# Expert tiles in another order, and zeros written behind each expert's end instead of over whole regions

## The chip, the cores and the metric

The kernel runs on one core of a Trainium2 chip. The metric is device time in microseconds (us). The kernel before was timed in 3 runs; lower is better.

## The reference

Two layer kinds (`L0`, `L1`) act on `x` of 8 x 256 = 2048 tokens with 256 features, in six steps:

```python
x = x + 0.5 * _L0_ffn_ref(_layernorm(x, axis=-1), ...)   # 8 experts, 176 hidden, 2 of them per token
x = x + _L0_attn_ref(_layernorm(x, axis=-1), ...)        # a gated recurrence over 256 steps
x = x + 0.5 * _L0_ffn_ref(_layernorm(x, axis=-1), ...)
x = x + 0.5 * _L1_ffn_ref(_layernorm(x, axis=-1), ...)   # 16 experts, 128 hidden, 2 of them per token
x = x + _L1_attn_ref(_layernorm(x, axis=-1), ...)        # softmax attention
x = x + 0.5 * _L1_ffn_ref(_layernorm(x, axis=-1), ...)
```

A feed-forward step scores the experts per token, takes the best two, computes `silu(x @ w1[e]) * (x @ w3[e]) @ w2[e]` for those two, weighs and adds them, and adds a shared expert that every token passes.

## The kernel before, in words

**Stages.** The six steps are the stages `f0`, `h`, `f0`, `f1`, `a`, `f1`, called here stages 0 to 5. Each engine has its own program, written out by hand for all six; semaphores with counts tie them together, and the order on an engine is the order of its code.

**A mixture stage** (0, 2, 3, 5). The tokens are 16 tiles of 128 in four groups. The front normalises them, computes the router's scores and the shared expert's first products (`L1145`). DVE picks two experts per token and gives each pair (token, choice) a slot in a DRAM array `slot_rows`: expert `e` owns the region of 2176 rows from row `e * SPACE`, and its rows lie there without gaps, `n_e` of them. POOL writes the rows to their slots by 32 indirect DMAs (`scatter`, `L664`), 8 per group, the fifth of the last group only when PE has begun the shared expert's second product (`down`, `L1173`).

**The tiles.** The experts' rows are worked on in `TILES` tiles of 128 rows, a number fixed at build: `FULL` tiles (28 in f0, 24 in f1) hold 128 rows of one expert, listed at run time, and `E` (8 or 16) *split* tiles hold two halves of 64 rows: one listed at run time, and one *fixed*, which is that of expert `e` for split tile `FULL + e`. Before the change the fixed half is the first 64 rows of the expert (in f1: the first behind the expert's share of the first `FIRST` = 8 tiles, which are listed before the last group is placed). Full tiles begin behind it (`past_first`, `moved_past`), then come the listed halves. The last half or tile of an expert can reach past its end, and what lies there must be finite, since PE transposes whole tiles by a product with the identity.

**Where those rows become finite.** In stage 0 SP reads the 8 ends from `f_end` (`L557`), writes 128 rows of zeros behind each (`L561`, semaphore `filled`) and waits for that ahead of the first tile. At the end of stage 0 it writes zeros over all 16 regions, 16 DMAs of 2312 KB (`L641`, semaphores `regions_zero`), and POOL waits for the low eight ahead of its first scatter of stage 2, for the high eight ahead of that of stage 3.

**SP's program for the tiles** (`load_rows`, `L564` to `L601`) loads tile `j` into `xs[j % 8]`. The register loads are `L568` (starts of tiles; a `TENSOR_LOAD` of as many registers as there are starts), the load of a full tile is `L595`, the two of a split tile `L599` (fixed half) and `L600` (listed half). Ahead of tile `j >= 8` it waits for PE's transposes of tile `j - 8` (`r_xT_psum`), and at `j % 4 == 0` for the rows' destinations that DVE works out from the tiles (`dest`, `L1978`):

```python
if j >= R:
    sp.wait_ge(*s["r_xT_psum"](j - R + (2 - j % 2 if m.PAIRED else 1)))
    if j % 4 == 0:
        sp.wait_ge(*s["dest"]((j - R) // 4 + 1))
```

So the loads go out in bursts of four. In f0 SP also loads the last 48 rows of some experts' `w2` (`load_rest`, `L613`, `L617`). PE turns the tiles at `L1376` (f0, two at a time), `L1254` (f1's full tiles, two transposes each, three tiles ahead of their product; the last full tile's step turns two, tiles 26 and 27, back to back) and `L1281` (f1's others).

**The lists.** DVE's `tile_lists` and `copy_lists` (`L1904` to `L1949`) make the starts and experts of the tiles; `experts` lets PE go on to `down` (`L1173`).

Of the kernel before, what the change touches and what calls it, by code (L numbers as in the profile page):

```python
# [13 lines left out]
P = 128  # L14
# [7 lines left out]
R = 8  # L22
# [67 lines left out]
def macaron_kernel(nc, a, out):  # L90

    ctx = ExitStack()
    with ctx:
# [19 lines left out]
        past_first = sb("past_first", [P, MAXE])  # L113
# [105 lines left out]
        f_moved = c(2, MAXE)  # L219
# [130 lines left out]
        regions_zero = [sem("low_regions_zero"), sem("high_regions_zero")]  # L350
# [28 lines left out]
        def stage(number, kind, prev):  # L379
# [12 lines left out]
            if mixes:  # L392
# [5 lines left out]
                if prev is None:  # L398
                    totals |= dict(ends=1, filled=16 * m.E)
# [128 lines left out]
        def _(sp):  # L528
# [9 lines left out]
            load_x(1)  # L538
            sp.wait_ge(routers_set, len(LAYERS))
# [9 lines left out]
            for n, s in enumerate(stages):  # L549
# [5 lines left out]
                if s["prev"] is None:  # L555
                    sp.wait_ge(*s["ends"](1))
                    _, ends = nc.values_load_multi_w_load_instructions(  # L557
                        f_end[0:1, 0:E], engines=(mybir.EngineType.SP,), min_val=0, max_val=E * SPACE - P,
                        skip_runtime_bounds_check_because="an expert has at most as many rows as there are tokens")
                    for e in range(E):  # L560
                        sp.dma_start(x_rows[bass.ds(ends[e], P), :], zeros[:, :]).then_inc(s["filled"].sem, 16)  # L561
# [13 lines left out]
                def load_rows(j):  # L575
# [80 lines left out]
        def _(pool):  # L656
# [57 lines left out]
            for n, s in enumerate(stages):  # L714
# [1735 lines left out]
```

## Time and profile before

| | |
|---|---|
| median of 3 runs | 794.21 us (793.47 to 795.93) |
| profiled execution, its own time | 796.67 us |
| its span, first to last instruction | 794.6 us |
| mean granted TensorE clock | 0.953 |
| busy: PE, DVE, ACT, POOL | 89%, 57%, 49%, 37% |
| DMA: packets, bytes | 102202, 137.19 MB |
| of it 16 clears of 2312 KB | L641, at the end of stage 0 |

Times of the trace are microseconds from the span's start. An engine's idle time is put down to what ended it. SPq rows are DMA issues on SP's queue: the time there is the issue alone, and the landing comes later. The stages' tile phases lie about at 73 to 160, 307 to 395, 454 to 527 and 694 to 767 us.

### The profile page before, as it was taken

How to read it: one execution, taken by the hardware profiler on the slowest of the kernel's cores; microseconds unless marked ns; L12 is line 12 of the kernel's file. 1: busy time of each engine (PE TensorE's matmuls, PEld its weight loads, DVE VectorE, ACT ScalarE, POOL GpSimd, SP SyncE). 2: the span in 40 equal slices, each digit the busy share in tenths (PEclk: the TensorE clock that was granted, in tenths of full speed). 3: DMA queues.
4: the chain of work that ended last, by engine and by line, in shares of the span. 5: the costliest groups of instructions: out<-in, count | busy, mean ns of one | idle time of the engine just before them, and what ended most of it. 6: DMA issues, size and time to landing. Idle time of an engine off the chain costs nothing. (4 is left out here: it accounts for less than half of the span.)

```text
span 794.6 us, 14310 instructions
## 1 busy us (share of the span) xinstructions
PE 708.9 (89%) x4174; PEld 459.7 (58%) x4174; DVE 450.1 (57%) x1792; ACT 389.4 (49%) x955; POOL 294.2 (37%) x312
## 2 busy tenths in 40 slices
PE   5998999989999997999977699998899988789991
PEld 3446666464455455666453378656677765468651
DVE  5562333359866561333369743338997866563338
ACT  3831444324545711434246446535788877446530
POOL 0473244412212571343506745550011132655550
PEclk9999999999999998999985999999999998899996
DMA  8944344369999993444287355525000011345529
GB/s 286 327 162 127 91 144 125 101 229 352 351 351 351 352 352 108 122 137 123 86 309 318 130 160 169 159 95 192 1 1 1 1 57 37 116 157 169 155 87 316
DMA packets 102202, 137.19 MB, mean 173 GB/s; under 512 B 12240, under 2 KB 91152, under 8 KB 101520
## 3 DMA queue, kind: packets, MB, share of 16 engines
q1 hardware_dynamic: 88688, 98.52, 39.8%
q0 software_dynamic: 13440, 37.77, 13.2%
q8 instruction: 36, 0.59, 0.3%
q14 instruction: 38, 0.31, 0.1%
HBM read 57.41 MB, written 78.84 MB: 171 GB/s over the span
## 5 line engine op out<-in xcount | busy, mean ns | idle before, releaser
L664 POOL DMA_INDIRECT f_result_rows<-arena x152 | 146.3, 962 | 186.1 <-ACT arena L858 167.0
L664 POOL DMA_INDIRECT slot_rows<-XN,slots x128 | 124.3, 971 | 139.8 <-DVE slots L1861 77.4
L1145 PE MATMUL bank<-XT,f_s 128*128 128x512 f32 (+1 forms) x256 | 124.3, 634 | 0.5 <-DMA f_s<-in_f_s 0.5
L1387 PE MATMUL bank<-w,arena 128*128 (+1 forms) x352 | 97.7, 480 | 0.0
L851 ACT ACTIVATE arena<-bank 128x128 f32<-128x128 f32 (+1 forms) x152 | 45.0, 296 | 98.2 <-PE bank L1387 57.9
L858 ACT ACTIVATE arena<-bank 128x256 f32<-128x256 f32 x152 | 54.5, 383 | 61.4 <-PE bank L1416 46.7
L1302 PE MATMUL bank<-w,arena 128*64 (+1 forms) x448 | 81.9, 386 | 0.1
L1145 PEld LDWEIGHTS bank<-XT,f_s 128*128 128x128 f32 (+1 forms) x256 | 48.5, 198 | 57.4 <-issue 56.6
L1387 PEld LDWEIGHTS bank<-w,arena 128*128 128x128 f32 (+1 forms) x352 | 50.5, 175 | 29.0 <-issue 9.8
L2147 DVE TENSOR_TENSOR arena<-arena,bank 128x176 f32<-128x176 f32 (+2 forms) x108 | 26.6, 274 | 70.2 <-ACT arena L851 69.0
L1302 PEld LDWEIGHTS bank<-w,arena 128*64 128x64 f32 (+1 forms) x448 | 53.0, 161 | 13.9 <-issue 1.6
L1173 PE MATMUL bank<-f_s,arena 128*128 128x256 f32 (+1 forms) x256 | 57.8, 381 | 2.4 <-DVE arena L1949 1.4
L1173 PEld LDWEIGHTS bank<-f_s,arena 128*128 128x128 f32 (+1 forms) x256 | 48.0, 189 | 13.0 <-issue 4.7
L806 ACT ACTIVATE arena<-bank 128x512 f32<-128x512 f32 (+1 forms) x32 | 19.1, 596 | 63.0 <-PE bank L1145 62.8
L2004 DVE TENSOR_TENSOR arena<-arena,bank 128x512 f32<-128x512 f32 (+1 forms) x32 | 21.9, 685 | 46.4 <-ACT arena L806 45.6
L1323 PE MATMUL bank<-w,arena 128*64 (+1 forms) x224 | 45.2, 383 | 2.6 <-DVE arena L2109 2.6
L2156 DVE COPY arena<-bank 128x192 f32<-128x192 f32 x72 | 22.4, 352 | 42.3 <-PE bank L1397 42.3
L744 POOL TENSOR_TENSOR X<-X,a_bo 128x512 f32<-128x512 f32 x8 | 10.1, 1268 | 86.0 <-ACT arena L1001 86.0
L1088 PE MATMUL bank<-ident,XN 128*128 128x128 f32 x192 | 33.3, 295 | 9.4 <-ACT XN L761 5.8
L1406 PE MATMUL bank<-w,arena 128*128 (+2 forms) x176 | 37.6, 384 | 3.2 <-DVE arena L2156 3.2
L1752 DVE BATCH_NORM_STATS2 st<-X 128x6 f32<-128x256 f32 x96 | 34.2, 414 | 5.6 <-DMA X<-in_x 5.0
L779 ACT ACTIVATE XT<-bank 128x512 f32<-128x512 f32 x48 | 27.9, 595 | 18.9 <-PE bank L1088 18.6
(227 smaller groups left out, 1286.3 us busy)
## 6 DMA issues: line engine op xcount, KB each, us to landing
slot_rows<-zeros SPq DMA_DIRECT2D x16, 2312.0 KB, 20.3
arena<-slot_rows SPq DMA_DIRECT2D x104, 136.0 KB, 3.0
XN<-f_result_rows SPq DMA_DIRECT2D x32, 256.0 KB, 5.3
Y<-f_result_rows SPq DMA_DIRECT2D x32, 256.0 KB, 6.1
arena<-slot_rows SPq DMA_DIRECT2D x96, 68.0 KB, 2.5
w<-in_f_w SPq DMA_DIRECT2D x1, 4096.0 KB, 16.7
w<-in_f_w SPq DMA_DIRECT2D x1, 2816.0 KB, 13.9
f_result_rows<-arena POOLq DMA_INDIRECT x152, 2.5
```

The costliest lines, as they stand in the source:

```text
L664: pool.indirect_dma_start(out=dst, out_offset=bass.IndirectOffsetOnAxis(ap=idx, axis=0), in_=src, in_offset=None).then_inc(done.sem, 16)
L779: act.activation(XT[:, :, at:at + 2 * P], bank[b][:, :].rearrange("p (k n) -> p k n", k=KD), ACT.Copy).then_inc(s["xT"].sem, 1)
L851: act.activation(sg[j % places][:, 0:m.H], of_tile(2, j, m.H), ACT.Silu).then_inc(s["r_silu"].sem, 1)
L858: act.activation(ys[q], of_tile(6, j, D), ACT.Copy).then_inc(s["r_y"].sem, 1)
L1088: last = pe.transpose(bank[b][:, at:at + P], XN[:, GT * g + t, k * P:(k + 1) * P], ident[:, :])
L1145: last = pe.matmul(bank[b + n % 2][0:kp, :], w[:, k, c * P:c * P + kp], XT[:, k, g * GW:(g + 1) * GW], start=(k == 0), stop=(k == KD - 1))
L1173: last = pe.matmul(down_bank(s, g, h)[:, t % 2 * D:(t % 2 + 1) * D], f_HT[0:kp, (g * nk + c) % HTS, t * P:(t + 1) * P], L["s2"][0:kp, c, : ...
L1302: last = pe.matmul(of_tile(2, j, 2 * m.H)[lanes], xsT[j % places][:, k, lanes], L["w13"][:, k, e, :], start=(k == 0), stop=(k == KD - 1))
L1323: last = pe.matmul(of_tile(6, j, D)[lanes], hT[j % places][0:kp, k, lanes], L["w2"][k][:, e, :], start=(k == 0), stop=(k == len(m.KH) - 1))
L1387: last = pe.matmul(of_tile(2, j, 2 * m.H)[lanes], p_xT[p % 2][:, 2 * i + k, lanes], L["w13"][:, k, e, :], start=(k == 0), stop=(k == KD - 1))
L1406: pe.matmul(of_tile(6, j, D)[lanes], p_hT[p % 2][:, c, lanes], L["w2"][0][:, e, :], start=True, stop=False, skip_group_check=True)
L1752: dve.bn_stats(st[:, i, :], X[:, i, :]).then_inc(s["stats"].sem, 1)
```

## The change

- An expert's rows are taken as full tiles from the first row, then listed halves, and the fixed half last. `past_first` and `moved_past` go; `copy_lists` works out the fixed halves' starts (`f_start[0:1, 2]`) in every mixture stage by one operation on DVE, where only f1 copied them before. In f0 the fixed half's address becomes a run-time one as well, and SP loads its 8 starts.
- `f_end` is written in every mixture stage, and SP writes 64 rows of zeros behind each expert's end, one DMA behind the load of each of the tiles 8 to 8 + E - 1, with a `TENSOR_LOAD` of four ends ahead of every fourth. Ahead of tile `FULL` it waits for all of them.
- The 8 fills ahead of the first tile of stage 0, the 16 clears of whole regions and POOL's waits for them go. One DMA of zeros over the first 128 rows is issued near the start, and POOL waits for it ahead of its first scatter.

```diff
             load_x(1)
+            sp.dma_start(x_rows[0:P, :], zeros[:, :]).then_inc(first_rows_zero, 16)
...
-                if s["prev"] is None:
+                ends = {}
+                def load_ends(first, n):
                     sp.wait_ge(*s["ends"](1))
-                    _, ends = nc.values_load_multi_w_load_instructions(
-                        f_end[0:1, 0:E], ...)
-                    for e in range(E):
-                        sp.dma_start(x_rows[bass.ds(ends[e], P), :], zeros[:, :]).then_inc(s["filled"].sem, 16)
+                    _, got = nc.values_load_multi_w_load_instructions(
+                        f_end[0:1, first:first + n], ...)
+                    for k in range(n):
+                        ends[first + k] = got[k]
+                def clear_behind(e):
+                    if e % 4 == 0:
+                        load_ends(e, 4)
+                    sp.dma_start(x_rows[bass.ds(ends[e], HALF), :], zeros[0:HALF, :]).then_inc(s["filled"].sem, 16)
...
+                    if j == m.FULL:
+                        sp.wait_ge(*s["filled"](16 * E))
                     if j == 0:
-                        if s["prev"] is None:
-                            sp.wait_ge(*s["filled"](16 * E))
                         sp.wait_ge(*s["rows_out"][0](16 * 2 * GT * (NG - 1)))
-                    if m.FIRST and j == m.FULL:
+                    if j == m.FULL:
                         starts(2, 0, E, 0)
...
-                        kept = x_rows[bass.ds(rows[2][e], HALF), :] if m.FIRST else x_rows[e * SPACE:e * SPACE + HALF, :]
-                        sp.dma_start(xs[HALF:P, q, :], kept).then_inc(s["row_in"][q].sem, 16)
+                        sp.dma_start(xs[HALF:P, q, :], x_rows[bass.ds(rows[2][e], HALF), :]
+                                     ).then_inc(s["row_in"][q].sem, 16)
...
                 for j in range(tiles):
                     load_rows(j)
+                    if R <= j < R + E:
+                        clear_behind(j - R)
...
-                if s["prev"] is None:
-                    for e in range(MAXE):
-                        sp.dma_start(x_rows[e * SPACE:(e + 1) * SPACE, :].rearrange("(t p) d -> p t d", p=P),
-                                     zeros[:, :].unsqueeze(1).broadcast_to((P, SPACE // P, ROW))
-                                     ).then_inc(regions_zero[e // MOE0.E], 16)
...
-                    if n == 2 and g == 0:
-                        pool.wait_ge(regions_zero[0], 16 * MOE0.E)
-                    if n == 3 and g == 0:
-                        pool.wait_ge(regions_zero[1], 16 * (MAXE - MOE0.E))
+                    if s["prev"] is None and g == 0:
+                        pool.wait_ge(first_rows_zero, 16)
...
-                    if s["prev"] is None:
-                        dve.tensor_copy(f_end[:, 0:E], carry(NG)).then_inc(s["ends"].sem, 1)
+                    dve.tensor_copy(f_end[:, 0:E], carry(NG)).then_inc(s["ends"].sem, 1)
...
-                    if m.FIRST:
-                        dve.tensor_copy(f_start[0:1, 2, 0:E], moved[0:1])
+                    dve.scalar_tensor_tensor(f_start[0:1, 2, 0:E], f_tilf[0:1, 1, 0:E], float(HALF), moved[0:1], ALU.mult, ALU.add)
```

SP around a burst of full tiles in f1, before and then with the change. `slot_rows<-zeros` is a clear behind an expert's end, `arena<-slot_rows` a tile's load; a row with ISA works out the address, and its wait stands there.

```order
L595 ISA [waits dest,r_xT_psum]
L595 DMA arena<-slot_rows 128x272
L595 ISA [waits r_xT_psum]
L595 DMA arena<-slot_rows 128x272
L595 ISA [waits r_xT_psum]
```
```order
L603 ISA [waits dest,r_xT_psum]
L603 DMA arena<-slot_rows 128x272
L559 TENSOR_LOAD arena [waits ends]
L569 ISA
L569 DMA slot_rows<-zeros 64x272
L603 ISA [waits r_xT_psum]
L603 DMA arena<-slot_rows 128x272
L569 ISA
L569 DMA slot_rows<-zeros 64x272
```

Between one load and the next now stands a clear, and behind the first load of the burst a register load too.

SP at f1's last full tile (23) and first split tile (24), before and then with the change:

```order
L595 ISA [waits r_xT_psum]
L595 DMA arena<-slot_rows 128x272
L568 TENSOR_LOAD arena x2
L599 ISA [waits dest,r_xT_psum]
L599 DMA arena<-slot_rows 64x272
L600 ISA
L600 DMA arena<-slot_rows 64x272
```
```order
L603 ISA [waits r_xT_psum]
L603 DMA arena<-slot_rows 128x272
L569 ISA
L569 DMA slot_rows<-zeros 64x272
L576 TENSOR_LOAD arena
L576 TENSOR_LOAD arena [waits filled]
L606 ISA [waits dest,r_xT_psum]
L606 DMA arena<-slot_rows 64x272
L608 ISA
```

The last clear and the wait for all clears have come between tile 23's load and the second register load; the two register loads themselves were there before.

SP between stage 0 and stage 2, before and then with the change:

```order
L638 DMA Y<-f_result_rows 128x2x256
L641 DMA slot_rows<-zeros 128x17x272 x16
L568 TENSOR_LOAD arena [waits starts]
L595 ISA [waits rows_out1,rows_out0]
L595 DMA arena<-slot_rows 128x272
```
```order
L647 DMA XN<-f_result_rows 128x2x256
L648 DMA Y<-f_result_rows 128x2x256
L576 TENSOR_LOAD arena [waits starts]
L603 ISA [waits rows_out1,rows_out0]
L603 DMA arena<-slot_rows 128x272
```

The 16 clears are gone; nothing takes their place.

## Rows read from the trace of the kernel before

**Rows 1.** The page: busy time of each engine, share of the span, instructions

```profile
PE 708.9 (89%) x4174; PEld 459.7 (58%) x4174; DVE 450.1 (57%) x1792; ACT 389.4 (49%) x955; POOL 294.2 (37%) x312
```

**Rows 2.** Timeline of SP, stages 0 to 2: start, us, what, times

```profile
70.78 4.49 SPq L595 DMA_DIRECT2D arena<-slot_rows  x8
...
81.50 9.85 SPq L595 DMA_DIRECT2D arena<-slot_rows  x8
...
174.35 109.29 SPq L641 DMA_DIRECT2D slot_rows<-zeros  x16
304.63 4.40 SPq L595 DMA_DIRECT2D arena<-slot_rows  x8
```

**Rows 3.** Timeline of PE, first and fifth turned pair of stages 0 and 2

```profile
73.90 0.47 PE L1376 MATMUL bank<-ident,arena 64*128 64x64 f32 x8 [1.22 <-DMA arena<-slot_rows]
87.27 0.41 PE L1376 MATMUL bank<-ident,arena 64*128 64x64 f32 x8
...
307.64 0.69 PE L1376 MATMUL bank<-ident,arena 64*128 64x64 f32 x8 [3.42 <-DMA arena<-slot_rows]
321.91 0.41 PE L1376 MATMUL bank<-ident,arena 64*128 64x64 f32 x8
```

**Rows 4.** Line L664, landings of stage 2's last scatters (290:301), then stage 0's (58:70)

```profile
DMA to landing us min/median/max: 3.5/4.8/6.8
...
DMA to landing us min/median/max: 2.4/2.4/3.5
```

**Rows 5.** Timeline of POOL, last scatter of stage 2

```profile
299.67 0.96 POOL L664 DMA_INDIRECT slot_rows<-XN,slots  x1 [0.30 <-issue]
```

**Rows 6.** Windows, PE: busy (times), granted clock, DMA share, GB/s

```profile
307.20:313.90 6.70, 5.42 (x23) 0.50 0.49 137
```

**Rows 7.** DVE by form, in 12:58 (no clears), then 246:290 (under clears)

```profile
L2004 DVE TENSOR_TENSOR arena<-arena,bank 128x512 f32<-128x512 f32 x6 | 4.1, 686 | 7.2 <-ACT arena L806 7.2
...
L2004 DVE TENSOR_TENSOR arena<-arena,bank 128x512 f32<-128x512 f32 x6 | 4.1, 687 | 6.1 <-ACT arena L806 6.1
```

**Rows 8.** Timeline of SP, stage 5, tiles 8 to 27

```profile
704.50 1.88 SPq L595 DMA_DIRECT2D arena<-slot_rows  x4
...
721.63 1.88 SPq L595 DMA_DIRECT2D arena<-slot_rows  x4
728.15 0.48 SPq L599 DMA_DIRECT2D arena<-slot_rows  x1
...
732.47 0.47 SPq L599 DMA_DIRECT2D arena<-slot_rows  x1
733.12 0.47 SPq L600 DMA_DIRECT2D arena<-slot_rows  x1
```

**Rows 9.** Lines L568 (723:726, 16 starts each: ns min/median/max) and L561 (fills)

```profile
L568 SPq TENSOR_LOAD <-arena x2: 968/1128/1288, 723.5 to 724.5; - x2
...
DMA to landing us min/median/max: 2.0/2.6/4.1
```

**Rows 10.** Timeline of PE, stage 5: tiles 8, 9 and 27 turned

```profile
706.67 0.44 PE L1254 MATMUL bank<-ident,arena 128*128 128x128 f32 x2 [0.51 <-DMA arena<-slot_rows]
708.36 0.38 PE L1254 MATMUL bank<-ident,arena 128*128 128x128 f32 x2
...
736.61 0.44 PE L1254 MATMUL bank<-ident,arena 128*128 128x128 f32 x2 [0.24 <-DMA arena<-slot_rows]
```

**Rows 11.** Stage 3, SP: loads 20 to 23 and 27; PE: 26 and 27 turned

```profile
481.95 3.08 SPq L595 DMA_DIRECT2D arena<-slot_rows  x4
...
493.10 0.48 SPq L600 DMA_DIRECT2D arena<-slot_rows  x1
496.31 0.60 PE L1254 MATMUL bank<-ident,arena 128*128 128x128 f32 x4
```

**Rows 12.** Timeline of PE: the waits at L1173 (stage 0) and L1145 (the start)

```profile
13.68 2.08 PE L1145 MATMUL bank<-XT,f_s 128*128 128x512 f32 x2 [0.47 <-DMA f_s<-in_f_s]
...
58.59 1.78 PE L1173 MATMUL bank<-f_s,arena 128*128 128x256 f32 x7 [0.70 <-DVE arena L1949]
```

More of the change, by code:

```diff
@@ L218, in macaron_kernel @@
         f_start = c(3, 48, dt=I32)
-        f_moved = c(2, MAXE)
+        f_moved = c(MAXE)
         f_list1 = c(2)
@@ L349, in macaron_kernel @@
         zeros_set = sem("zeros_set")
-        regions_zero = [sem("low_regions_zero"), sem("high_regions_zero")]
+        first_rows_zero = sem("first_rows_zero")
         routers_set = sem("routers_set")
@@ L397, in stage @@
                                up=NG * nk, silu=NG * nk, hid=NG * nk, down=NTT, shared_added=NTT)
-                if prev is None:
-                    totals |= dict(ends=1, filled=16 * m.E)
+                totals |= dict(ends=1, filled=16 * m.E)
                 totals |= dict(dest=tiles // 4)
@@ L553, in _ @@
                 E = LAYERS[s["kind"]]["m"].E
-                if s["prev"] is None:
+                ends = {}
+                def load_ends(first, n):
                     sp.wait_ge(*s["ends"](1))
-                    _, ends = nc.values_load_multi_w_load_instructions(
-                        f_end[0:1, 0:E], engines=(mybir.EngineType.SP,), min_val=0, max_val=E * SPACE - P,
+                    _, got = nc.values_load_multi_w_load_instructions(
+                        f_end[0:1, first:first + n], engines=(mybir.EngineType.SP,), min_val=0, max_val=E * SPACE - P,
                         skip_runtime_bounds_check_because="an expert has at most as many rows as there are tokens")
-                    for e in range(E):
-                        sp.dma_start(x_rows[bass.ds(ends[e], P), :], zeros[:, :]).then_inc(s["filled"].sem, 16)
+                    for k in range(n):
[4 more added lines that the diff above has]
+                    sp.dma_start(x_rows[bass.ds(ends[e], HALF), :], zeros[0:HALF, :]).then_inc(s["filled"].sem, 16)
                 m = LAYERS[s["kind"]]["m"]
@@ L1706, in constants @@
                 dve.tensor_scalar(upper[:, :], tokens[:, 0:1], float(HALF), None, ALU.is_gt).then_inc(numbers_set, 1)
-                dve.tensor_scalar(past_first[:, :], region[:, :], float(HALF), None, ALU.add).then_inc(numbers_set, 1)
                 dve.memset(XN[:, :, D:ROW], 0.0).then_inc(numbers_set, 1)
+                dve.wait_ge(numbers_set, 5)
+                dve.tensor_scalar(XN[:, :, TOKEN], tokens[:, :], float(T), None, ALU.add).then_inc(numbers_set, 1)
                 dve.wait_ge(numbers_set, 6)
-                dve.tensor_scalar(XN[:, :, TOKEN], tokens[:, :], float(T), None, ALU.add).then_inc(numbers_set, 1)
-                dve.wait_ge(numbers_set, 7)
             def shared_add(s, g):
@@ L1867, in routing @@
                 nkinds = 3 if m.FIRST else 2
-                moved = f_moved[:, 0, 0:E] if m.FIRST else region[:, 0:E]
-                moved_past = f_moved[:, 1, 0:E] if m.FIRST else past_first[:, 0:E]
+                moved = f_moved[:, 0:E] if m.FIRST else region[:, 0:E]
                 def first_lists():
@@ L1914, in tile_lists @@
                     chain(dve.scalar_tensor_tensor(rest, own, -2.0, half, ALU.mult, ALU.add))
[L1915 removed]
+                    dve.scalar_tensor_tensor(f_base[:, 1, 0:E], moved, 1.0 / P, f_bound[:, 1, 0:E], ALU.mult, ALU.subtract)
                     chain(dve.tensor_tensor_scan(f_bound[:, 2, 1:E + 1], ones[:, 0:E], rest, float(2 * m.FULL), ALU.mult, ALU.add))
                     dve.tensor_scalar(f_past[:, kinds, 0:E + 1], f_bound[:, kinds, 0:E + 1], tokens[:, 0:1], None, ALU.is_lt)
[L1918 removed]
+                    chain(dve.scalar_tensor_tensor(f_base[:, 2, 0:E], moved, 1.0 / HALF, f_bound[:, 2, 0:E], ALU.mult, ALU.subtract))
                     dve.tensor_tensor(pick, f_past[:, kinds, 0:E], f_past[:, kinds, 1:E + 1], ALU.subtract)
@@ L1958, in limits @@
                     dve.tensor_copy(fixed[:, 0, :], iota[:, 0:E])
-                    dve.tensor_tensor(fixed[:, 1, :], carry(NG), moved, ALU.subtract)
+                    dve.scalar_tensor_tensor(fixed[:, 1, :], f_tilf[:, 1, 0:E], -float(HALF), carry(NG), ALU.mult, ALU.add)
                     chain(dve.tensor_copy(f_lane[:, :, 0:full], f_spread[:, :, 0:full]))
-                    chain(dve.tensor_scalar(fixed[:, 1, :], fixed[:, 1, :], float(HALF), float(HALF), ALU.min, ALU.add))
+                    chain(dve.scalar_tensor_tensor(fixed[:, 1, :], fixed[:, 1, :], float(HALF), moved, ALU.add, ALU.subtract))
                     chain(dve.tensor_tensor(fixed, fixed, f_spread[:, :, at:end], ALU.subtract))
```

4 lines of the change are left out of this document (removed).

## Prediction

> **What bounds the kernel now.** The page first: PE is busy for 89% of the span [rows 1], and inside the experts' tiles it works without a gap, so a microsecond counts there only if PE waits for it. I therefore looked for PE's waits that end with a tile's rows, and then for what SP and POOL do before them. The longest is at the start of stage 2's tiles: PE waits 3.42 us for the first pair, against 1.22 us at the same place of stage 0 [rows 3]. The others that bear on the change are in f1: 0.51 us at tile 8 and 0.24 us at tile 27 of stage 5 [rows 10], where SP's loads come just in time.
>
> **The clears of whole regions.** SP issues the 16 of them from 174.35 on for 109.29 us [rows 2], and the last is still in flight when stage 2's scatters end. They do not slow the engines: the same product on DVE takes 687 ns under them and 686 ns in stage 0 [rows 7]. SP itself has nothing else to do then, and POOL's waits for them are no price either: its scatters stay gated by slots and by PE. What they hold up is the landing of the scatters. Stage 2's last eight land 3.5 to 6.8 us after their issue, median 4.8; those of stage 0 take 2.4 to 3.5, median 2.4 [rows 4]. The last is issued at 299.67 [rows 5] and SP's first tile load at 304.63 [rows 2], 4.96 us later. With 2.4 us of landing and the same 0.2 us to the issue it is 302.3, **2.3 us earlier**. PE still has 1.1 us to wait, since its own work ended at 304.22 (307.64 less 3.42), so nothing else takes the place of that wait. I take all 2.3; the other bound is 1.3, if only the slowest landing of stage 0 (3.5 for 4.8) is reached.
>
> The wait also costs clock. In 307.20 to 313.90 PE was granted 0.50 of the full clock, its lower level of 1.2 GHz [rows 6], after the 3.42 us of waiting. From the first to the fifth turned pair stage 2 takes 14.27 us (307.64 to 321.91), stage 0 after its shorter wait 13.37 us (73.90 to 87.27) [rows 3]. I take that difference, **0.9 us**, as given back; the bounds are 0 and 0.9. Together -3.2 us.
>
> **The start of stage 0's tiles: nothing.** The 8 fills and their wait go, but the first load (70.78 us, [rows 2]) waits for the scatters too. The fills are issued ahead of the register load of the starts, and those lists are out by 58.59, when PE goes on with them [rows 12]; a fill lands 4.1 us after its issue at most [rows 9], so `filled` has been complete for some 8 us when the first load goes out. What hides the fills is the rest of the scatters.
>
> **The extra zeros near the start.** One DMA more on SP ahead of the router's and the shared expert's weights. PE waits 0.47 us for those weights at 13.68 [rows 12], so an issue slot, some 0.5 us by SP's spacing in [rows 8] (four in 1.88 us), is on the path. I take +0.4; bounds 0 and 0.9 (136 KB more ahead in the rings).
>
> **DVE's lists.** `f_end` is new in stages 2, 3 and 5, and the fixed halves' starts are new in stages 0 and 2 (in f1 they replace a copy). PE waits 0.70 us for these lists ahead of `down` (`L1173`) [rows 12], and POOL's last four scatters wait for `down`, so what DVE adds there is on the path. A mean operation of DVE takes 0.25 us (450.1 us for 1792, [rows 1]); these have 8 or 16 columns and, but for the copies' place in the line, nothing waits on them alone, so I take a third of it. Five of them: +0.4; bounds 0.2 and 1.2 (the mean for each). In f1 one operation of the first lists goes, beside other work.
>
> **SP in f0.** Four clears and one register load go into each of two bursts per stage. The two bursts of tiles 8 to 15 take SP from 81.50 for 9.85 us, of which eight issues of 0.5 us are work, and PE turns tiles 8 and 9 only at 87.27 [rows 2, 3]: tile 9, put back by a register load and a clear (1.05 us, below) from about 82.0, still has a lead of 4.2 us. Cost 0, hidden by PE's products of the tiles ahead; were that lead gone, tile 9 would be late first. The fixed half's run-time address and the register load of 8 starts fall into SP's wait for `dest`, of which it has some 3 us per burst (9.85 less 4, over two bursts).
>
> **SP in f1.** This is where the change can cost. A full tile takes PE 1.69 us (tile 8 at 706.67 to tile 9 at 708.36, [rows 10]), four some 6.6. Before, SP issues four loads in 1.88 us [rows 8] and then idles. Now a burst holds four loads at 0.5 us, four clears and a register load of four ends. No row shows a clear of 64 rows; the nearest is the load of 64 rows, one every 0.65 us (732.47 to 733.12, [rows 8]), the lower bound a full load's 0.5. A register load of sixteen takes 0.97 to 1.29 us [rows 9], so one of four lies between a quarter of that and all of it; with some fixed part I take 0.4. A burst is then 0.5 x 4 + 0.65 x 4 + 0.4 = 5.0 us: under 6.6, so SP does not fall behind from burst to burst, but the later loads of one are later.
>
> Tile 9: issued at 704.50 + 0.5 + 0.4 + 0.65 = 706.05 in place of 705.0, and PE turns it at 708.36 [rows 10], a lead of 2.3. Tile 8 was turned 2.17 us after its issue (704.50 to 706.67), tile 27 3.49 us after its own (733.12 to 736.61) [rows 8, 10]. These are my bounds for a landing. The wait is 0 to 1.2; I take 0.2, by tile 8 at this very place, in both f1 stages: +0.4.
>
> The boundary to the split tiles: before, both register loads fall into the idle time ahead of `dest`. Now, in stage 5, the last clear is issued at 721.63 + 4.5 = 726.1, the first register load ends at 727.6, the clear lands at 728.7 (fills took 2.6 us in the median, 2.0 to 4.1, [rows 9]), and only then the second register load of 1.29 us runs. The first split load goes out at about 730.0 in place of 728.15, and with one issue every 0.65 us tile 27's second half at 734.55 in place of 733.12. PE would turn tile 27 at 736.37 without a wait. By the bounds of 2.17 and 3.49 us it waits 0.35 to 1.7 us, against 0.24 now: +0.1 to +1.4, I take the middle, +0.8. In stage 3 the same sum gives tile 27 at 495.0 in place of 493.10, while PE wants it at 496.5 [rows 11]: a wait of 0.7 to 2.0, and 1.2 more if the burst is again stretched to 3.08 us as at 481.95. It was not waited for there before, so the landing was under 3.4; I take +0.9. Together +1.7.
>
> Of the Trainium skill two rules bear on this, both from "DMA: Bandwidth & Descriptors". The section on issuing engines says that the sequencer's time to start a DMA is usually small beside the DMA itself. By that rule the clears would cost nothing in f1. The trace shows 0.5 us of issue against 2.2 of landing for one, but five to nine items in a row here. The section on the anatomy of one DMA says that most of a fixed 2.0 us is the receipt of the write, longest where the target is HBM. That speaks against a wait for a store between two loads; by its 2.0 us (an estimate for this clear) the boundary would cost some 0.6 us less in each f1 stage than with the 2.6 of the fills.
>
> **The sum**, against the profiled execution's own 796.67 us: -3.2 + 0.4 + 0.4 + 0.4 + 1.7 = -0.3. That execution lies 2.5 us over the median of 794.21; in the median's terms the forecast is **793.9 us**. No change that can be measured: 0.3% (2.4 us) is about what a measurement of this kernel can tell from none.
>
> **Rivals.**
>
> *SP's additions are hidden.* Landings are at 2.2 us and a clear at 0.5, so tiles 9 and 27 are in time: -3.2 + 0.2 = -3.0, 791.2 us. For it: at every other place SP is idle most of a period. Against it: tile 27 already came late once with nothing added. It is also what the skill's rule on issuing would give. Chance 0.21.
>
> *SP is late at f1's boundary.* The wait for the clears, with the second register load behind it, holds tiles 24 to 27; landings take 3.5 us as for tile 27 of stage 5, and the stretched burst is there again. Tile 9: 1.2 twice, boundaries 1.4 and 3.2: 7.0 - 3.2 + 0.8 = +4.6, 798.8 us. It decides from the point where the two f1 stages together wait 4.8 us more. Chance 0.15.
>
> *The clears did not hold the scatters.* If the late landing of stage 2 comes from the scatters themselves, the gain is nil and the costs stay: +2.9, 797.1 us. Against it: the scatters are the same eight at the same pace in stage 0, and the clears are the only traffic that stage 0 lacks there. Chance 0.06.
>
> The forecast has 0.58. **Range:** 791.0 to 797.6 takes in the first and third rivals and leaves out the tail of the second. Faster by over 0.3%: 0.21; within: 0.58; slower: 0.21.
>
> **What would show it.** Stage 2's last scatters landing in 2.4 us, and PE's wait at the first pair at about 1.1 us with a lower clock for half as long: the gain is right. L606's first issue in f1 about 1.8 us later against its `dest`, with PE waiting 1 to 2 us at tile 27: the cost is right. It would be wrong if PE waited anywhere between tiles 10 and 26, if f0's tiles showed a wait, or if stage 2's first load were still 4 to 5 us behind the last scatter.

## The result, and the profile after

The changed kernel takes **799.07 us** (median of 14 runs, 795.33 to 802.95) against 794.87 for the kernel before on the same chip (14 runs, 793.47 to 800.00). The ratio is 1.0041, 95% interval 1.0023 to 1.0058: 3.3 us slower (1.8 to 4.6), where 793.9 was forecast, with 791.0 to 797.6 as the range. The forecast missed. All differences in time below come from such ratios; the two medians alone lie 4.2 us apart.

The gain is in the profile after. Stage 2's last eight scatters, the first tile load and PE's first two pairs, and the window in which the kernel before had half the clock:

```profile
DMA to landing us min/median/max: 2.4/2.5/3.1
...
301.19 0.96 POOL L669 DMA_INDIRECT slot_rows<-XN,slots  x1 [0.30 <-issue]
...
303.87 4.39 SPq L603 DMA_DIRECT2D arena<-slot_rows  x8
...
306.80 0.46 PE L1379 MATMUL bank<-ident,arena 64*128 64x64 f32 x8 [1.05 <-DMA arena<-slot_rows]
308.50 0.47 PE L1379 MATMUL bank<-ident,arena 64*128 64x64 f32 x8 [1.24 <-DMA arena<-slot_rows]
...
307.20:313.90 6.70, 5.46 (x33) 1.00 0.42 125
```

The scatters land 2.5 us after their issue in place of 4.8 [rows 4], the load follows the last of them by 2.7 us in place of 4.96 [rows 2, 5], and PE's wait is 1.05 us in place of 3.42 [rows 3]. The half-clock window [rows 6] is at full clock (1.00). That last point is partly a lucky draw: seven of the nine profiles without the large clears do have a stretch of half clock right behind the first pair, half as long as before (after_again: 0.51 from 304.3 to 307.7 us, for 0.50 from 307.2 to 313.9). PE also waits at the second pair, 1.24 us here, where it waited 0.84 us for ACT before.

The loss is in both f1 stages, where the full tiles end. PE, tiles 24 to 27, stage 3 and then stage 5 (in brackets: us idle before, and what ended it):

```profile
492.66 0.44 PE L1257 MATMUL bank<-ident,arena 128*128 128x128 f32 x2 [1.73 <-DMA arena<-slot_rows]
...
496.67 0.44 PE L1257 MATMUL bank<-ident,arena 128*128 128x128 f32 x2 [0.32 <-DMA arena<-slot_rows]
...
732.54 0.44 PE L1257 MATMUL bank<-ident,arena 128*128 128x128 f32 x2 [1.14 <-DMA arena<-slot_rows]
...
736.69 0.44 PE L1257 MATMUL bank<-ident,arena 128*128 128x128 f32 x2 [0.45 <-DMA arena<-slot_rows]
```

At tile 24 nothing waited before; in stage 5 of the kernel before it reads:

```profile
732.74 0.38 PE L1254 MATMUL bank<-ident,arena 128*128 128x128 f32 x2
```

SP's timeline of the same place in stage 5: tile 20's load, the clears and loads up to tile 23, then tile 24's two halves:

```profile
720.22 0.40 SPq L603 DMA_DIRECT2D arena<-slot_rows  x1
721.14 0.48 SPq L569 DMA_DIRECT2D slot_rows<-zeros  x1
721.83 0.41 SPq L603 DMA_DIRECT2D arena<-slot_rows  x1
...
724.70 0.45 SPq L603 DMA_DIRECT2D arena<-slot_rows  x1
725.34 0.48 SPq L569 DMA_DIRECT2D slot_rows<-zeros  x1
729.33 0.55 SPq L606 DMA_DIRECT2D arena<-slot_rows  x1
730.06 0.51 SPq L608 DMA_DIRECT2D arena<-slot_rows  x1
```

The two register loads in between, one row for each f1 stage (ns min/median/max, first and last start), then one row each for the loads of four ends, the clears and the tile loads of stage 3:

```profile
L576 SPq TENSOR_LOAD <-arena x2: 1227/1446/1664, 486.6 to 488.3; - x2
...
L576 SPq TENSOR_LOAD <-arena x2: 1149/1187/1225, 725.9 to 727.9; - x2
...
L559 SPq TENSOR_LOAD <-arena x4: 299/310/543, 462.9 to 481.2; - x4
...
L569 SPq DMA_DIRECT2D slot_rows<-zeros x16: 479/480/2085, 463.3 to 486.1; - x16
...
L603 SPq DMA_DIRECT2D arena<-slot_rows x16: 333/444/473, 462.5 to 485.4; - x16
```

Read backwards from tile 24 of stage 5: its second half is issued at 730.06 and lands 2.4 us later (732.5); PE had been free since 731.40 (732.54 less 1.14). Relative to PE at tile 8 (706.67 before, 705.00 after) the first half is issued at +24.33 us after and at +21.48 before [rows 8, 10]: **2.85 us later** (stage 3: +25.11 for +21.45, 3.66 us later), at a place whose lead was thus 1.7 us (2.85 less the wait of 1.14). A tile and its clear take 1.30 us of SP (0.44 and 0.48, the rest address work), so a burst of four takes 5.6 us (720.22 to 725.82) in place of 1.88. In stage 5 SP waits 0.8 us for the last clear (727.0 to 727.9), in stage 3 hardly at all; there one clear of 2085 ns had made SP late. Both come and go: the other profiles with clears up to tile 23 and the register loads at tile 24 have a wait for the last clear of 0.4 to 1.1 us in every f1 stage, and none has an issue over 1.4 us ahead of tile 24.

The pair of profiles hides how much is lost: their own times are 796.67 and 796.76 us, since each drew its own stretches of half clock. The same window of stage 4, before and then after (length, PE's busy time and instructions, granted clock, DMA share, GB/s):

```profile
655.30:662.10 6.80, 5.99 (x25) 0.50 0.02 6
```

```profile
655.30:662.10 6.80, 4.79 (x32) 1.00 0.06 22
```

Nothing in that stage was changed, yet it takes 151.5 us before (first product on `a_wq`, 543.17, to stage 5's first turned tile, 694.65) and 148.9 after (543.90 to 692.77). Over the profiles of all kernels below it lies between 148.5 and 153.4, with no order by kind. So I compare stretches that hold no such draw, and medians of many runs.

### The profile page after: what moved, and what is told of

The parts are those of the page before. It is cut to its first block and busy times, and to the rows that moved or that the text cites. A ratio compares the mean times of both kernels' runs of the same rounds, so it can differ in the third digit from the quotient of the medians.

```text
span 795.0 us, 14461 instructions
## 1 busy us (share of the span) xinstructions
PE 705.7 (89%) x4174; PEld 456.5 (57%) x4174; DVE 451.0 (57%) x1794; ACT 389.8 (49%) x955; POOL 294.9 (37%) x312
## 5 line engine op out<-in xcount | busy, mean ns | idle before, releaser
L1390 PE MATMUL bank<-w,arena 128*128 (+1 forms) x352 | 95.8, 474 | 0.0
L2100 DVE COPY arena<-bank 128x128 f32<-128x128 f32 x44 | 12.8, 291 | 43.6 <-PE bank L1314 39.0
```

The lines of the kernel that those rows point to most:

```text
L1390: last = pe.matmul(of_tile(2, j, 2 * m.H)[lanes], p_xT[p % 2][:, 2 * i + k, lanes], L["w13"][:, k, e, :], start=(k == 0), stop=(k == KD - 1))
```

## The experiments

Each row is a kernel of this study. Times against the kernel before in the same group of runs (ratio, 95% interval; 0.001 is 0.8 us). "f1" is the sum, over stages 3 and 5, from PE's turning of tile 8 to its first turning of halves (after: 464.66 to 500.53 and 705.00 to 740.55), in one profile of each kernel. "Clears" says whether the large clears are there; "slow" stands where they ran at 307 GB/s and not at 351, which the second group takes up.

| kernel | ratio | f1, us | clears |
|---|---|---|---|
| before | 1 | 67.4 | yes |
| changed kernel | 1.0041 [1.0023, 1.0058] | 71.4 | no |
| after_again | 1.0033 [1.0007, 1.0058] | 71.2 | no |
| after_pad | 1.0057 [1.0031, 1.0082] | 71.8 | no |
| regs_early | 1.0058 [1.0035, 1.0082] | 72.9 | no |
| both_pad | 1.0073 [1.0040, 1.0105] | 73.1 | yes |
| order_pad | 0.9995 [0.9973, 1.0018] | 67.1 | yes |
| small_dummies | 1.0014 [0.9991, 1.0038] | 67.3 | yes |
| thin_dummies | 1.0029 [1.0001, 1.0057] | 68.1 | yes |
| row_dummies | 1.0049 [1.0026, 1.0071] | 68.7 | yes |
| early_clears | 0.9990 [0.9967, 1.0014] | 66.9 | no |
| early_pad | 0.9986 [0.9960, 1.0011] | 67.2 | no |
| early4 | 0.9993 [0.9972, 1.0014] | 67.0 | no |
| best | 0.9951 [0.9931, 0.9972] | 67.7 | no |
| best_again | 0.9998 [0.9983, 1.0014] | 68.8 | no |
| order_only | 1.0118 [1.0085, 1.0150] | 66.6 | yes, slow |
| before_moved | 1.0120 [1.0092, 1.0148] | 67.5 | yes, slow |
| both_clears | 1.0201 [1.0166, 1.0236] | 71.3 | yes, slow |

### First group: each half of the change alone, and the small clears moved

**after_again** is the changed kernel unchanged.

> The changed kernel itself, a second time, so that the other kernels of this group have it on the same chip. Theory (SP reaches tile 24 of the 16-expert layer late): again 3 to 4 us above the kernel before, and again a DMA wait of TensorE of 1 to 2 us at tile 24 of both 16-expert stages (1.73 and 1.14 us in the first profile). Rival (the first 14 runs drew badly): within 1 us of the kernel before.

It came out 2.6 us above (0.6 to 4.6), a little under the 3 to 4: the loss is real. The waits are another matter. In this profile PE has no wait for rows at tile 24 of stage 3 and 0.55 us at that of stage 5; the rest is at tiles 19 and 27 (0.30 and 0.18 in stage 3, 1.40 at tile 27 of stage 5). The f1 stretches are as long as in the first profile (71.2 and 71.4 us), and SP's first load of halves is again late, by 2.4 and 2.7 us. So what repeats is SP's delay and the length of the stretch, not the tile at which PE waits for it.

**order_only** has the large clears and their waits back as they were before; the small ones stay in the first stage alone:

```diff
+                if s["prev"] is None:
+                    for e in range(MAXE):
+                        sp.dma_start(x_rows[e * SPACE:(e + 1) * SPACE, :]...
-                    if R <= j < R + E:
+                    if s["prev"] is None and R <= j < R + E:
                         clear_behind(j - R)
```

> The changed kernel with the 16 large clears and their two waits put back, and the small clears left to the first stage alone: only the new order of the rows is left of the change. Theory: SP issues in the 16-expert stages what it issued before plus one register load at tile 24 (1.2 us), so at most 0.5 us is lost at each of them, and the large clears cost what they did before: 0 to +1.5 us against the kernel before. Rival (the new order itself is slow: the second register load and the halves' first transfers): +3 us or more, with the wait at tile 24 as long as in the changed kernel.

+9.4 us, outside both. But f1 took 66.6 us, with no wait at tile 24: in f1 the new order was not what cost. PE's first pair of stage 2 shows where it went, and a window over the large clears (last two numbers: DMA share and GB/s):

```profile
315.95 0.69 PE L1390 MATMUL bank<-ident,arena 64*128 64x64 f32 x8 [13.01 <-DMA arena<-slot_rows]
...
200.00:280.00 80.00, 75.60 (x357) 40.87 (x356) 52.69 (x205) 46.83 (x78) 24.45 (x27) 1.00 1.01 307
```

**both_clears** has them back and keeps the small ones.

> The changed kernel with the 16 large clears and their two waits put back, the small ones kept. Theory: the large clears cost 3 to 4 us here as they did before (the wait for rows in the third stage of 3.4 us and the half-clock stretch behind it return), so +6 to +8 us against the kernel before. Rival (removing them gave nothing in the usual run, only in the one profiled): as the changed kernel, +3 to +4 us.

+16 us, again with 12.39 us of wait in stage 2, which explains the excess over both theories. Against order_only it costs 0.0083 more, 6.6 us with an interval of about 4 to either side: the small clears.

**early_clears** moves eight of f1's small clears:

```diff
+                    early_clears = 8 if m.FIRST else 0
+                    if early_clears and j == R - 1:
+                        for e in range(early_clears):
+                            clear_behind(e)
-                    if R <= j < R + E:
-                        clear_behind(j - R)
+                    if R <= j < R + E - early_clears:
+                        clear_behind(early_clears + j - R)
```

> The changed kernel with the first eight small clears of the 16-expert stages issued ahead of tile 8, in the 7 us in which SP has nothing to issue, and the other eight behind tiles 8 to 15: the same transfers, none of them between tiles 16 and 23. Theory: SP is free by tile 24, the DMA waits there fall from 1.73 and 1.14 us to below 0.5, and with the gain of the large clears kept the kernel is at 0 to -3 us against the kernel before. Rival (the transfers or their landings delay the tiles, not SP's time): the same +3 to +4 us, the waits only moved. Second rival (the new order is slow): +2 us or more with the wait at tile 24 kept.

-0.8 us, as the theory had it. This edit takes away two things at once, the clears between tiles 16 and 23 and the wait for the last of them in front of tile 24's loads. From tile 9 on nothing waits for rows in either stage; all that is left is tile 8, which waits longer than after (0.54 and 0.45), since the eight clears stand ahead of its load. In early_clears:

```profile
468.91 0.44 PE L1261 MATMUL bank<-ident,arena 128*128 128x128 f32 x2 [0.95 <-DMA arena<-slot_rows]
...
708.61 0.44 PE L1261 MATMUL bank<-ident,arena 128*128 128x128 f32 x2 [0.95 <-DMA arena<-slot_rows]
```

### Second group: 64 bytes

The change also drops the tile `past_first`, 64 bytes a partition, and so moves all tiles behind it. Four kernels test that: the kernel before with only that tile's declaration moved behind the weights, and three with an unused tile in its place:

```diff
+        pad = sb("pad", [P, MAXE])
         spare = sb("spare", [P, MOE1.TILES])
```

> The kernel before, with nothing changed but the place of one small tile: past_first (64 bytes a partition) is declared behind the weights of the second stage, so that zeros, the weights and all tiles between stand 64 bytes lower, as in the changed kernel. Theory (the large clears are slow in the new order because their source zeros stands elsewhere: 305 to 315 GB/s from 195 us on, where the kernel before had 351): the clears slow down here too, the first rows of the third stage wait 12 to 13 us, and the time is 8 to 12 us above the kernel before. Rival (the place of the tile means nothing): within 1 us of the kernel before, clears at 351 GB/s.

> The kernel with the new order and the large clears, with an unused tile of 64 bytes a partition in the place of past_first, so that everything behind it stands where it stood before. Theory (place of zeros): the clears are back at 351 GB/s, the wait in the third stage falls from 13 to 3 or 4 us, and the time is 0 to +2 us against the kernel before; that is then the price of the new order. Rival (the new order slows the clears in another way): +10 us, as without the tile.

> The changed kernel with the same unused tile of 64 bytes in the place of past_first. Theory (only the large clears feel the place, and they are gone): as the changed kernel, +3 to +4 us against the kernel before, with the wait at tile 24. Rival (the shift by 64 bytes slows other transfers too, and the changed kernel's loss is that): 0 to -3 us.

> The changed kernel with the first eight small clears of the 16-expert stages ahead of tile 8 and the unused tile of 64 bytes. Theory (place means nothing without the large clears): as the same kernel without the tile, 0 to -1.5 us against the kernel before. Rival (place matters to the other transfers): 2 us or more below the one without the tile.

before_moved: +9.5 us, with nothing but the place changed; order_pad: -0.4 us. The windows over the clears, before_moved and then order_pad:

```profile
200.00:280.00 80.00, 75.60 (x358) 40.99 (x357) 52.73 (x205) 46.88 (x78) 24.38 (x26) 1.00 1.01 308
```

```profile
200.00:280.00 80.00, 75.59 (x358) 40.96 (x357) 52.74 (x204) 46.87 (x78) 24.22 (x26) 1.00 1.12 351
```

So **the new order of rows costs nothing that can be measured** (order_pad, -2.1 to +1.4 us), and the 10 us belong to the large clears at one place of SBUF. Without them the place does not matter as far as these runs tell: after_pad and early_pad stand 4.5 and -1.1 us off, beside 3.3 and -0.8 without the tile (after_pad a little above the +3 to +4 expected). Between these two, on one chip, lie 0.0071, 5.6 us: that is what eight clears per f1 stage cost where the change puts them. f1's stretches show 4.6 of it.

### Third group: the gain, the dose, and a better version

**both_pad** is both_clears with the unused tile; **early4** has `early_clears = 4`; **best** has eight early clears and the unused tile, the clear of the first rows behind the loads of x at the start, and both register loads of the halves four tiles earlier:

```diff
-                    if j == m.FULL:
+                    if j == m.FULL - 4:
                         starts(2, 0, E, 0)
```

> New order, small clears in every stage, the large clears put back, and the unused tile of 64 bytes in the place of past_first. Against after_pad it has the large clears alone, at their 351 GB/s. Theory (they cost what the stretch from the second stage's first multiplication to the third stage's first pair lost in the profiles: 129.7 and 130.4 us with them, 127.4 to 127.7 without): 2 to 3 us above after_pad, so +7 to +8 us against the kernel before. Rival (they cost nothing in the usual run): as after_pad, +4.5 us.

+5.8 us, below the +7 to +8 of the theory and above the +4.5 of the rival: 1.3 above after_pad, with an interval from about -2 to +4.5 for the difference (each against the kernel before in its own group): too wide to size the gain. The profiles do better. From stage 1's first product on `h_wf` to stage 2's first pair, nine kernels without the large clears take 127.4 to 127.9 us, seven with them at their fast place 129.5 to 131.6 (129.7 before): **2.5 us** between the medians, 127.6 and 130.2, and that is the wait. In the tiles behind it, up to the stage's end, the medians are 85.7 (84.0 to 86.3) and 86.6 (86.1 to 86.8): **0.9 us**, where the half-clock stretch is shorter and the second pair waits a little longer.

> The changed kernel with only four small clears ahead of tile 8 in the 16-expert stages and the other twelve behind tiles 8 to 19, so that tiles 20 to 23 have none. Theory (what counts is that SP is free when tile 24's loads fall due): the waits at tile 24 are gone as with eight, and the time is within 1 us of that kernel, -1 to 0 us against the kernel before. Rival (each clear costs by its number between the tiles, wherever): between the changed kernel and the one with eight, +1 to +2 us, the waits of 0.5 to 1 us still there.

-0.6 us, the theory. No clears in the last burst before tile 24, and with it no wait for the last of them, are enough; a price per clear does not show.

> Eight small clears ahead of tile 8, the unused tile of 64 bytes, both register loads of the halves four tiles earlier, and the clear of the first rows behind the loads of the rows of x at the start. Theory: the register loads leave SP free at the boundary and give 0 to 0.7 us in each of the four expert stages, the start 0 to 0.5 us: -1.5 to -4 us against the kernel before. Rival (nothing waits there any more): -1 us, as without them.

-3.9 us, inside the expectation and clearly faster. Its f1 stretches are no shorter than those of early_pad, though, so the profile did not show what would have made it so. The clock does: its 12 runs had a mean granted clock of 0.9616, those of the kernel before in the same group 0.9582. By the 0.5 us per 0.001 at the end of this document that difference alone is some 1.7 us (an estimate). Hence its repeat below.

**zero_shift** gives each large clear a source 16 bytes further on (`zeros[:, 4 * e:4 * e + ROW]`, the tile 64 columns wider).

> One look at the kernel with the new order and the large clears at the first place of zeros, where large clear number e reads its zeros from 16 e bytes further on. Theory (the rate hangs on where in SBUF the source begins): the clears' landings follow each other by 6.7 us for some shifts and by 7.4 us or more for others, with the slow ones at shifts of a fixed remainder. Rival (it is the place of something else that moved with it): all at one distance, 6.7 us.

The rival held, in one run: the landings of the first ten clears follow each other by 6.7 to 7.6 us, as at the old place without shifts (6.7 to 7.5 in order_pad), with 344 GB/s over the same window, 5.15 us of wait in stage 2, 795.42 us.

```profile
200.00:280.00 80.00, 75.61 (x358) 40.98 (x357) 52.75 (x200) 46.32 (x78) 23.35 (x26) 1.00 1.10 344
```

### Fourth group: issue, rows or bytes

**small_dummies** is order_pad with 16 extra transfers per f1 stage where the small clears would stand; **regs_early** is after_pad with best's change of the register loads; **zeros_lower** has the unused tile behind `zeros` and not ahead of `spare`.

```diff
+                    if m.FIRST and R <= j < R + E:
+                        if (j - R) % 4 == 0:
+                            starts(0, j, 4, 0)
+                        at = j - R + (E if n == 5 else 0)
+                        sp.dma_start(unread[at:at + 1, :], zeros[0:1, :]).then_inc(unread_set, 16)
```

> New order, large clears, no small clears after the first stage (the kernel that stood level with the one before), and in the 16-expert stages behind each of tiles 8 to 23 one transfer of a single row of zeros to rows that nothing reads, with a load of four registers ahead of each fourth: SP's instructions of the small clears without their 63 other rows and without the wait for them. Theory (SP's time for issuing is what counts): the wait at tile 24 comes back in both stages and the time is 2 to 5 us above the kernel without them, +2 to +5 us against the kernel before. Rival (the rows in the DMA engines, or the wait for their landing): within 1 us of the kernel before.

My theory missed: +1.1 us, no wait at tile 24. The row of the 16 issues in stage 3 (ns) shows why it was no fair copy, since one row is issued in 0.29 us and a tile with its transfer in 0.86:

```profile
L642 SPq DMA_DIRECT2D unread_rows<-zeros x16: 275/287/311, 466.6 to 486.5; - x16
```

> The changed kernel with the tile of 64 bytes and both register loads of the halves moved from tile 24 to tile 20 in the 16-expert stages (28 to 24 in the others); the clears stay behind tiles 8 to 23. Theory (SP's work between tile 20 and tile 24 is one sum: a load moved within it helps only as far as SP had idle time there): SP has under 1 us of slack per four tiles with the clears, so the loads at tile 24 come at most 1 us earlier and the time is 0 to 2 us below the changed kernel, +2 to +4 us against the kernel before. Rival (the register loads at the boundary are the loss): 3 us or more below it, +1 to -1 us against the kernel before.

+4.6 us, above the +2 to +4 and no better than after_pad. The register loads ran 478.9 to 481.1, ahead of tile 20, and the wait at tile 24 was 1.64 and 1.41 us all the same. The theory's reason, that SP's work is one sum, is only half of it. What SP waited for in front of tile 24's loads, in stage 3 and then in stage 5:

```profile
SPq L607 <- DMA slot_rows<-zeros: 2.3, 1, 2.3
...
SPq L607 <- DMA slot_rows<-zeros: 1.6, 1, 1.6
```

With the register loads gone from that place, SP stood still until the last clear had landed, 2.3 and 1.6 us, where the register load had covered part of it before (wait of 0.1 and 0.9 us in the changed kernel, 0.8 and 0.7 in after_pad). So the wait for the clears is a part of the loss, beside their issues. No kernel here keeps the clears where they are and drops that wait, so its share stands untested.

> The fastest kernel so far, a second time on another occasion. Theory: again 2 to 5 us below the kernel before. Rival (it drew well): within 1.5 us of it.

-0.2 us, with an interval that leaves out -3.9 and even -1.5: the rival. Now the mean granted clocks were alike (0.9589, and 0.9585 for the kernel before). The two results of the same kernel disagree; their mean is -2 us. That a version beats the kernel before is not shown.

> One look at the kernel with the new order and the large clears, with spare, region and zeros 64 bytes lower than in the kernel before and everything behind zeros where it stood there. Theory (the place of zeros itself slows the clears): 305 to 315 GB/s, 12 to 13 us of wait in the third stage. Rival (the place of what lies behind it): 351 GB/s and 3 to 5 us.

The theory: one run of 809.49 us, 12.74 us of wait, 307 GB/s.

```profile
200.00:280.00 80.00, 75.52 (x360) 41.04 (x359) 53.68 (x193) 45.99 (x77) 22.97 (x26) 1.00 1.01 307
```

### Fifth group: 64 rows at fixed places

small_dummies with `unread[at * HALF:(at + 1) * HALF, :]` and `zeros[0:HALF, :]`, and once more with `0:4` for the columns.

> As small_dummies, but each of the 32 extra transfers writes 64 full rows of zeros, at fixed places that nothing reads: the rows and bytes of the small clears, without their address work (0.17 us each) and without the wait for them. Theory (SP's time alone): an issue takes 0.48 us in place of 0.29, a tile and its transfer 1.05 to 1.15 us, so SP comes to tile 24 about 1 us later than with one row and 1 us earlier than with clears; the wait at tile 24 is 0 to 0.7 us and the time 0 to +2.5 us against the kernel before. Rival (the bytes in the engines): the waits at tile 24 are as long as in the changed kernel (1.1 to 1.7 us), +3 to +5 us.

> The same with only 16 bytes of each of the 64 rows. Theory (SP's time goes by rows, not bytes): issue times and the time of the whole as with full rows, within 1 us. Rival (bytes): as with one row, issues of 0.29 us, within 1 us of small_dummies, and the kernel with full rows stands 2 us or more above it.

The issues in stage 3, full rows:

```profile
L642 SPq DMA_DIRECT2D unread_rows<-zeros x16: 452/462/827, 462.2 to 483.2; - x16
```

With 16 bytes a row the median is 452 ns: **SP's time does not go by a transfer's bytes**, and a tile load behind it takes 0.44 us in place of 0.33. It is not the number of rows alone either: a tile's load of 128 rows, with nothing of the sort ahead of it, takes 0.33 us, and that of 64 rows 0.47 [rows 8]. A tile and its transfer take 1.13 us. PE waits again in stage 5 at tile 26 or 27 (0.65 us thin, 1.35 full). As times, +2.3 and +3.9 us. The second lies above my 0 to 2.5, and the 1.6 us between them are within the intervals.

SP's first load of halves, counted from PE's turning of tile 8, puts the kernels in one order. It is at +21.45 us in order_pad, order_only and small_dummies (as in the kernel before), at +22.0 to +22.2 with thin rows, +22.3 and +22.7 with full ones, at +23.8 to +25.1 in the changed kernel, its repeat and after_pad, and at +25.0 and +25.5 in regs_early. f1 takes 66.6 to 67.4, 68.1, 68.7, 71.2 to 71.8 and 72.9 us. So the loss follows SP's delay. The two steps between full rows and the clears are their address work (1.30 us per tile for 1.13) and the wait for the last of them; these runs do not part the two, and whether bytes in the engines add to it stays open.

## Why the prediction was wrong

**The large clears: right in the profiles.** Forecast 2.3 us for the landings and 0.9 for the clock; measured 2.5 and 0.9. The first load followed the last scatter by 2.7 us (2.6 forecast) and PE's wait was 1.05 (1.1).

**Stage 0's tiles and f0's bursts: right,** at nothing: no tile of f0 behind the first two pairs waits for rows. **The start: not told.** PE's wait for `f_s` is 0.65 in place of 0.47 us, for +0.4, but it lies anywhere between 0 and 1.6 us over the profiles, at 1.61 in before_moved, which has no extra transfer there; from PE's first instruction to stage 0's first pair it is 65 to 69 us. **DVE's lists:** the wait ahead of `down` grew from 0.70 to 0.78 us in stages 0 and 2, +0.1 to 0.2 in all for +0.4. **Tile 9:** no wait, for +0.4.

**f1's boundary: this is the step that failed,** +1.7 for both stages where the f1 stretches show 4.0 in the changed kernel (3.8 in its repeat, 4.5 in after_pad). I had SP's first load of halves 1.85 us late; it was 2.85 and 3.66 us late, and 2.4 to 3.0 in the other two. Three things went into it. I took a burst for 5.0 us, from loads of 0.5 and clears of 0.65; it is 5.6, since address work comes with every item. I left the stretched issue of stage 3 to a rival; it came in this profile, as one clear of 2.08 us, and neither in that of the repeat nor in that of after_pad, which lose as much without it. And I priced the delay at tile 27, which waited before, and not at tile 24, the first whose load stands behind everything that was added: its lead of 1.7 us was gone after 2.85 us of delay. The wait for the last clear, which I did have, is as I took it: 2.5 us from its issue to the second register load (725.34 to 727.88), for 2.6. The fixed 2.0 us of the Trainium skill ("DMA: Bandwidth & Descriptors", the section on the anatomy of one DMA, which follows a DMA issued from GpSimd) would have been too short for this clear, issued from SP. The prediction named a wait between tiles 10 and 26 as what would prove it wrong, and that is what is seen. PE catches up slowly afterwards, as a split tile costs SP two issues of 0.65 us and PE 1.6 us, so tile 27 waits a second time.

The rival of SP late at f1's boundary had the place and came near the time (798.8), but some 5 of its 7.0 us are landings of 3.5 us and waits at tile 9, neither of which is there: tile 24's second half lands in 2.4 us. That its total fits is luck, as the next lines show.

**The sum.** With the measured terms, the start left out, it is -3.4 + 0.2 + 4.0 = +0.8 us, and the ratios say +3.3 and +2.6 (with the unused tile +4.5), so about 2 us of the slowdown are not placed. The kernels with early clears show the same from the other side: by the terms, with up to 0.8 us more at tile 8 than in the kernel before, they should stand at -2.8 to -3.8 us, and stand at -0.6 to -1.1; two of the three intervals leave the sum out. So part of the gain seems to be missing in the usual run. The granted clock points at one part of it. A stretch of half clock shorter by 3.4 us should by itself lift a run's mean clock by 0.002, but over eight groups of runs without the large clears it is 0.0003 above that of the kernel before on the same chip. By 0.5 us per 0.001 that would be most of the 0.9 us (argued, not shown by a run of its own). The rest stays open: the one comparison that would size the gain (both_pad with after_pad) is too wide.

The Trainium skill says in "DMA: Bandwidth & Descriptors", on issuing engines, that the sequencer's time to start a DMA is usually small relative to the DMA itself. The trace agrees for one clear (0.48 us against about 2.5 to its landing). It does not carry over to a row of them: four with their tile loads took 5.6 us of SP, of the 6.5 us in which PE works through four tiles.

## What to carry over

Cost work that is added to a queue by the period of what it shares the queue with: add up every item of a burst with its address work (here 1.30 us for a load and a clear, not 0.9), and follow the delay to the first consumer behind the sum, not to the one that waited before. Look for the queue's idle time first: the 32 clears cost some 5 us between tiles 8 and 23 (after_pad with early_pad), and the kernel was level with the one before when four or eight of each sixteen were issued in the idle time before tile 8. When moving an instruction takes no time off, look at what it had covered: the register loads had hidden part of the wait for a clear. When a variant moves tiles in SBUF, keep their places with an unused tile before comparing, and repeat a good result, with its granted clock beside it, before believing it.

## What the runs showed of the hardware

- The 16 large clears ran at 351 GB/s, or at 307 GB/s in every kernel in which `zeros` stood 64 bytes lower: four of four, against seven of seven at 344 to 351 at the old place. The first two of the 16 land 6.7 to 7.0 us apart at either place; the DMA share falls from 1.12 to 1.01. It costs 9.5 us here, through a wait of 13 us for the rows of stage 2. Shifting only the source upwards by 0 to 240 bytes did not do it. Why 64 bytes downwards do is open; zeros_lower leaves `spare`, `region` and `zeros` as the only tiles whose place can matter.
- SP issues a transfer of one row of zeros in 0.29 us and one of 64 rows in 0.45 us, be they 16 bytes wide or full, at fixed places; at a place from a register it is 0.48 us, and a load and a clear together take 0.17 us more than a load and a transfer to a fixed place. A tile's load of 128 rows takes 0.33 us alone and 0.44 behind such a transfer.
- The runs of one kernel spread by 5 to 11 us, and the granted clock goes with most of that: over the 14 runs of the changed kernel a clock lower by 0.001 goes with 0.5 us more (0.965 with 795.33 us, 0.955 with 802.95), and a straight line through them accounts for 59% of the variance.
